# A new order of the pieces on four engines, and the values' bias moved to the split of the attention result

## The edit

1. The lists of pieces of the four engines get a new order. The order in which loads are issued stays.
2. `y_high` is cut in two: `y_high` keeps the products with g0's high part and waits for that alone, `y_mixed` has those with its low part.
3. The two halves of x^T of b = 0 have a semaphore each.
4. `const_row` and its helpers go. `out_hi` and `out_lo` add the values' bias, which is constant over a head's softmax, as they split the attention result.
5. `attn_out(b, c, d)` is cut by feature half d; the one for d = 0 no longer waits for the second half of the heads.
6. The warm-up matmuls read a zeroed tile that VectorE sets, and not the identity.
7. `x4_norm(0, 0)` on GpSimd has a semaphore of its own.

```diff
@@ scalar
+                if c == 0:                      # in adj_low_sum
+                    act.wait_ge(deg_s, NT)
...
             def xT_hi(b, d):
-                act.wait_ge(xt_in[b], 16 * (2 - b))
+                act.wait_ge(xt0_in[d] if b == 0 else xt1_in, 16)
...
-                copy(OT[b][:, H, gr, cq], ps[:, out_bank(m), cq]).then_inc(ot_h, 1)
+                nc.scalar.activation(OT[b][:, H, gr, cq], ps[:, out_bank(m), cq], ACT.Identity,
+                                     bias=cols[:, BV, gr:gr + 1]).then_inc(ot_h, 1)
+            row_sum(0)
             xT_hi(0, 0)
+            xT_hi(1, 0)
             xT_hi(0, 1)
+            adjacency(0)
             g0_hi()
+            adjacency(1)
             wv0_hi()
-            xT_hi(1, 0)
+            row_sum(1)
+            gate_weights("w4")
             y_hi(0, 0)
+            row_sum(2)
             y_hi(0, 1)
             xT_hi(1, 1)
...
@@ vector
-                TT(OT[b][:, L, gr, cq], ps[:, out_bank(m), cq], f32(OT[b][:, H, gr, cq]), ALU.subtract).then_inc(ot_l, 1)
+                STT(OT[b][:, L, gr, cq], ps[:, out_bank(m), cq], cols[:, BV, gr:gr + 1], f32(OT[b][:, H, gr, cq]),
+                    ALU.add, ALU.subtract).then_inc(ot_l, 1)
...
+            warm_operand()
+            adjacency_low(0)
             xT_lo(0, 0)
+            adjacency_low(1)
             g0_lo()
+            wv0_lo()
             xT_lo(0, 1)
-            wv0_lo()
             y_lo(0, 0)
+            bias_columns()
             y_lo(0, 1)
...
@@ tensor
             def y_high(b, d):
-                    pe.wait_ge(setup_l, 1)
+                    pe.wait_ge(setup_h, 1)
...
-                    mm(ps[:, 4 * b + 2 + q, :], w[:, L, d, c], HTS[b][:, H, d], start=False, stop=False)
+            def y_mixed(b, d):
+                if d == 0 and b == 0:
+                    pe.wait_ge(setup_l, 1)
+                for q in range(DT):
+                    c = slice(q * P, (q + 1) * P)
+                    mm(ps[:, 4 * b + 2 + q, :], W["g0"][:, L, d, c], HTS[b][:, H, d], start=False, stop=False)
...
-            def attn_out(b, c):
-                pe.wait_ge(ot_l, 4 * b + 3 + c)
+            def attn_out(b, c, d):
+                pe.wait_ge(ot_l, 4 * b + 2 * d + c + 1)
...
             values(7, 3)
-            attn_out(1, 0)
-            attn_out(1, 1)
+            attn_out(1, 1, 0)
+            attn_out(1, 1, 1)
```

More of the change, by code:

```diff
@@ L298, in store @@
                 for tiles in (half(0), half(1)) if b == 0 else (half(0), slice(2, 3), slice(3, 4)):
-                    sp.wait_ge(x4_r[b], tiles.stop)
+                    if b == 0 and tiles.start == 0:
+                        sp.wait_ge(x4_gp, 1)
+                    else:
+                        sp.wait_ge(x4_r[b], tiles.stop - (2 if b == 0 else 0))
                     settle(sp)
@@ L644, in out_hi @@
                 act.wait_ge(pv, m + 1)
-                copy(OT[b][:, H, gr, cq], ps[:, out_bank(m), cq]).then_inc(ot_h, 1)
+                nc.scalar.activation(OT[b][:, H, gr, cq], ps[:, out_bank(m), cq], ACT.Identity,
+                                     bias=cols[:, BV, gr:gr + 1]).then_inc(ot_h, 1)
+            row_sum(0)
             xT_hi(0, 0)
+            xT_hi(1, 0)
             xT_hi(0, 1)
+            adjacency(0)
             g0_hi()
+            adjacency(1)
             wv0_hi()
-            xT_hi(1, 0)
+            row_sum(1)
+            gate_weights("w4")
             y_hi(0, 0)
+            row_sum(2)
             y_hi(0, 1)
             xT_hi(1, 1)
+            row_sum(3)
+            adj_low_sum(0)
+            gate_weights("wd")
             values_hi(0, 0)
-            row_sum(0)
-            row_sum(1)
             values_hi(0, 1)
-            row_sum(2)
-            row_sum(3)
             rel_hi(0, 0)
+            direct_hi("wk")
+            w1_hi()
             rel_hi(0, 1)
+            gate_weights("u3")
             rel_squares(0, 0)
+            y_hi(1, 0)
             rel_squares(0, 1)
-            y_hi(1, 0)
+            adj_low_sum(1)
             y_hi(1, 1)
[L667 to L672, removed]
             centred_squares(0, 0, 0)
             centred_squares(0, 0, 1)
+            rel_hi(1, 0)
             x1s_hi(0, 0)
-            rel_hi(1, 0)
-            gate_weights("wd")
+            x1s_hi(0, 1)
             values_hi(1, 0)
+            values_hi(1, 1)
+            gate_weights("w5")
             rel_hi(1, 1)
-            x1s_hi(0, 1)
-            values_hi(1, 1)
-            gate_weights("u3")
+            t_hi(0, 0)
             rel_squares(1, 0)
             rel_squares(1, 1)
-            t_hi(0, 0)
-            gate_weights("w5")
             t_hi(0, 1)
@@ L707, in _ @@
             x2_hi(1, 0)
+            z_tanh(0, 0, 0)
+            z_tanh(0, 0, 1)
             x2_hi(1, 1)
+            hv_tanh(0, 0, 0)
+            hv_tanh(0, 0, 1)
             first_h(1, 0)
             first_h(1, 1)
[L711 to L714, removed]
+            a_hi(1, 0, 0)
             h_hi(0, 0, 0)
-            a_hi(1, 0, 0)
-            a_hi(1, 0, 1)
-            h_hi(0, 0, 1)
             hn_hi(0, 0, 0)
             hn_hi(0, 0, 1)
+            a_hi(1, 0, 1)
+            r_tanh(1, 0, 0)
+            r_tanh(1, 0, 1)
+            h_hi(0, 0, 1)
             a_hi(0, 1, 0)
             a_hi(0, 1, 1)
[L723 to L728, removed]
             r_tanh(0, 1, 0)
@@ L734, in _ @@
             hv_tanh(1, 0, 1)
+            h_hi(1, 0, 0)
+            hn_hi(1, 0, 0)
+            h_hi(1, 0, 1)
             z_tanh(0, 1, 0)
+            hn_hi(1, 0, 1)
+            hv_tanh(0, 1, 0)
+            direct_hi("wo")
+            hv_tanh(0, 1, 1)
             z_tanh(0, 1, 1)
[L737 to L746, removed]
             a_hi(1, 1, 0)
             a_hi(1, 1, 1)
+            h_hi(0, 1, 0)
+            r_tanh(1, 1, 0)
+            hn_hi(0, 1, 0)
+            r_tanh(1, 1, 1)
+            hn_hi(0, 1, 1)
+            z_tanh(1, 1, 0)
+            hv_tanh(1, 1, 0)
             a_hi(0, 2, 0)
+            h_hi(0, 1, 1)
             a_hi(0, 2, 1)
-            r_tanh(1, 1, 0)
-            r_tanh(1, 1, 1)
+            hv_tanh(1, 1, 1)
+            direct_hi("wq")
+            h_hi(1, 1, 0)
             r_tanh(0, 2, 0)
+            z_tanh(1, 1, 1)
             r_tanh(0, 2, 1)
[L755 to L758, removed]
+            hn_hi(1, 1, 0)
             z_tanh(0, 2, 0)
+            hn_hi(1, 1, 1)
             z_tanh(0, 2, 1)
-            h_hi(1, 1, 0)
+            hv_tanh(0, 2, 0)
             h_hi(1, 1, 1)
-            hv_tanh(0, 2, 0)
             hv_tanh(0, 2, 1)
-            hn_hi(1, 1, 0)
-            hn_hi(1, 1, 1)
             a_hi(1, 2, 0)
@@ L788, in _ @@
             exponential(5)
+            qk_hi(0, 2)
+            prob_copy(0)
+            qk_hi(0, 3)
             exponential(6)
             exponential(7)
-            prob_copy(0)
+            prob_copy(1)
+            v_copy(0, 0)
             exponential(8)
-            prob_copy(1)
+            prob_copy(2)
             exponential(9)
             exponential(10)
+            v_copy(0, 1)
+            prob_copy(3)
             x3T_hi(1, 0)
-            prob_copy(2)
             exponential(11)
@@ L818, in _ @@
             exponential(23)
+            prob_copy(9)
             exponential(24)
-            prob_copy(8)
-            out_hi(0)
             exponential(25)
+            prob_copy(10)
             qk_hi(1, 2)
-            prob_copy(9)
             exponential(26)
             exponential(27)
+            out_hi(1)
             exponential(28)
+            prob_copy(11)
             exponential(29)
-            prob_copy(10)
-            qk_hi(1, 3)
             exponential(30)
-            prob_copy(11)
             exponential(31)
+            prob_copy(12)
             exponential(32)
             exponential(33)
-            out_hi(1)
-            prob_copy(12)
-            v_copy(1, 0)
             prob_copy(13)
             exponential(34)
+            qk_hi(1, 3)
             exponential(35)
+            prob_copy(14)
             exponential(36)
-            prob_copy(14)
-            v_copy(1, 1)
-            exponential(37)
-            exponential(38)
-            prob_copy(15)
-            exponential(39)
-            out_hi(2)
-            prob_copy(16)
-            exponential(40)
-            exponential(41)
-            prob_copy(17)
-            exponential(42)
-            exponential(43)
-            prob_copy(18)
-            exponential(44)
+            exponential(37)
+            prob_copy(15)
+            exponential(38)
+            exponential(39)
+            prob_copy(16)
+            out_hi(2)
+            v_copy(1, 0)
+            exponential(40)
+            prob_copy(17)
+            exponential(41)
+            exponential(42)
+            prob_copy(18)
+            exponential(43)
+            exponential(44)
+            prob_copy(19)
+            v_copy(1, 1)
             exponential(45)
-            prob_copy(19)
```

(287 more changed lines are left out.)

367 lines of the change are left out of this document (159 added, 208 removed).

## The computation

```python
# 0: q = x Wq^T, k = x Wk^T, v = x Wv^T; rel = adj^T * (q k^T); rel /= norm(rel, axis=2)
x = layernorm(x + rel @ v)
# 1: symmetric degree normalization of adj
x = layernorm(x + norm_adj @ (x @ weight) + bias)
# 2: gated unit, 3 steps on h = x
a = adj @ h; z = sigmoid(W3 [a, a] + U3 h); r = sigmoid(W4 [a, a] + U3 h)
hv = tanh(W5 [a, a] + U5 (r * h)); h = (1 - z) * h + z * hv
x = layernorm(x + h)
# 3: attention, 8 heads of 32, masked by adj
out = softmax(q k^T / sqrt(32) + (1 - adj) * -1e9) @ v
x = layernorm(x + out @ Wo + bo)
```

## Where the time went without the edit

| what | value |
|---|---|
| median of 3 runs | 287.58 us (286.33 to 290.39) |
| profiled execution, slowest core | 285.6 us span |
| spans of the 8 cores | 283.6 to 285.6 us |
| PE busy | 269.7 us (94%), 1644 matmuls |
| DVE / ACT / POOL busy | 214.5 (75%) / 161.5 (57%) / 109.9 (38%) us |
| share of PE in the chain that ended last | 78% |

### Profiler output for the unedited kernel

How to read it: one execution, slowest core, us unless ns; L and a number is a source line. 1 busy time by engine, 2 the same in 40 slices (tenths; PEclk the granted TensorE clock), 3 DMA queues, 4 the chain that set the end, 5 groups by cost and what they waited for, 6 DMA issues and landing times.

```text
span 285.6 us, 4799 instructions; the slowest of 8 cores (283.6 to 285.6 us)
## 1 busy us (share of the span) xinstructions
PE 269.7 (94%) x1644; PEld 216.4 (76%) x1644; DVE 214.5 (75%) x512; ACT 161.5 (57%) x347; POOL 109.9 (38%) x137
## 2 busy tenths in 40 slices
PE   6999999889999999999999999998999999999990
PEld 6988877778888888887888877785777787666770
DVE  0376889979577649793375948989999969998774
ACT  1276876175347361472423612539898979998510
POOL 1015699825720057000000002005685555876631
PEclk9999999989999999999999999999899999999996
DMA  6999200000000000000000000058931743810022
GB/s 174 282 339 303 101 21 0 2 0 0 0 2 1 0 3 0 0 0 2 0 0 2 0 0 0 2 119 191 201 81 36 168 94 84 184 32 3 0 76 73
DMA packets 7944, 18.41 MB, mean 64 GB/s; under 512 B 1520, under 2 KB 1776, under 8 KB 7664
## 3 DMA queue, kind: packets, MB, share of 16 engines
q1 hardware_dynamic: 7920, 18.10, 24.5%
HBM read 8.66 MB, written 1.05 MB: 34 GB/s over the span
## 4 chain that ended last, share of the span: by engine, by line
PE 78%; DVE 9%; ACT 5%; issue 3%; DMA 2%; POOL 1%; POOLq 0%; DVEq 0%
PE ps L1496 15%; PE ps L1498 14%; PE ps L1497 14%; PE ps L1755 10%; PE ps L1519 9%; PE ps L1772 5%; PE ps L1743 5%; DMA sc<-in_w 2%; ACT sc L632 1%; DVE ra L1007 1%; PE ps L1692 1%; PE ps L1541 1%; DVE fa L1002 1%; PE ps L1547 1%; ACT fa L577 1%
## 5 line engine op out<-in xcount | busy, mean ns | idle before, releaser
L405 POOL TENSOR_SCALAR sc<-sc,rsum 128x512 f32<-128x512 f32 x64 | 43.4, 698 | 23.9 <-DVE rsum L1137 23.8
L344 POOL TENSOR_TENSOR rstd<-veps,mhalf 128x2 f32<-128x2 f32 x16 | 12.0, 753 | 103.5 <-DVE veps L1096 88.4
L632 ACT ACTIVATE sc<-sc,nmax 128x512 f32<-128x512 f32 x64 | 45.9, 721 | 0.9 <-DVE nmax L1131 0.8
L1131 DVE CUSTOM_DVE_ANT_0 sc<-ps,mask 128x512 f32<-128x512 f32 x64 | 42.0, 683 | 1.0 <-issue 0.4
L1755 PE MATMUL ps<-ident,sc 128*128 128x128 f32 x256 | 36.1, 280 | 0.7 <-ACT fa L639 0.6
L1755 PEld LDWEIGHTS ps<-ident,sc 128*128 128x128 f32 x256 | 29.5, 143 | 9.1 <-POOL sc L405 3.6
L987 DVE TENSOR_TENSOR ra<-ps,ra 128x512 fp32r<-128x512 f32 x20 | 13.6, 689 | 27.1 <-ACT ra L555 27.0
L1519 PE MATMUL ps<-adjT,ra 128*128 128x512 f32 x128 | 31.6, 399 | 0.6 <-DVE ra L1045 0.5
L1519 PEld LDWEIGHTS ps<-adjT,ra 128*128 128x128 f32 x128 | 23.7, 188 | 6.9 <-DVE ra L1045 1.0
L555 ACT CAST ra<-ps 128x512 fp32r<-128x512 f32 x20 | 11.5, 585 | 25.1 <-PE ps L1519 24.2
L1496 PE MATMUL ps<-ra 128*128 128x256 f32 (+2 forms) x56 | 19.3, 363 | 1.2 <-DVE nmax L1131 0.9
(11 more groups left out here) (197 smaller groups left out, 694.6 us busy)
## 6 DMA issues: line engine op xcount, KB each, us to landing
ra<-ra SPq DMA_DIRECT2D x32, 128.0 KB, 2.4
adjT<-ra SPq DMA_DIRECT2D x32, 128.0 KB, 2.4
sc<-in_w_T SPq DMA_DIRECT2D x3, 512.0 KB, 13.9
adj_n<-in_adj SPq DMA_DIRECT2D x1, 1024.0 KB, 9.9
fa<-in_x SPq DMA_DIRECT2D x2, 512.0 KB, 15.9
mask<-in_adj_T SPq DMA_DIRECT2D x1, 1024.0 KB, 17.8
mask<-in_qkv SPq DMA_DIRECT2D x1, 768.0 KB, 4.5
out<-xn SPq DMA_DIRECT2D x3, 256.0 KB, 2.0
```

The lines of the kernel that those rows point to most:

```text
L405: pool.tensor_scalar(SC[:, s % RING], SC[:, s % RING], rsum[:, s:s + 1], 1.0, ALU.mult, ALU.mult).then_inc(nrm, 1)
L632: nc.scalar.activation(SC[:, s % RING], SC[:, s % RING], ACT.Exp, bias=nmax[:, s:s + 1], scale=-1.0, accum_out=esum[:, s:s + 1]).then_inc( ...
L1131: nc.vector.tensor_tensor_reduce(out=SC[:, s % RING], in0=ps[:, scores_of(g) + u], in1=mask[:, 2 * pair + u], scale=-1.0, scalar=3.0e38, o ...
```

## Measured

Slower: a run takes 5.3% more time than it did.

The changed kernel takes 303.28 us (median of four runs, the lowest 302.91) against 287.64 us before (median of four runs too), or 15.6 us more. One of its four runs, at 318.1 us, was slow on one die alone; the ratio of 1.0528 (95% interval 1.0463 to 1.0593) leaves it out, and the median without it is 303.19 us.

What follows compares the result with a forecast made beforehand. The prediction took TensorE to bound the kernel before, so a late start is paid nearly in full: 287.6 us + 18.5 debit - 6 credit = 300 us, likely between 294 and 306.

Steps and rivals of the forecast that it cites:

- the gate: Start of layer 0: ScalarE's list delays g0_hi behind adj^T, the first product 15 us later; VectorE adds about 3 us.
- The debit: Late start of layer 0 up to the scores, including VectorE's delay and TensorE's lower clock: about 18.5 us lost.
- The cut of `y_high`: Layer 0: cutting y_high in two saves nothing, as g0's high part is itself the late one.
- The load: ScalarE's list ahead of g0_hi: adjacency(0) waits for adj^T, issued at 6.50 us and landing 17.8 us later, at 24.3.
- The credit: TensorE's idle and low-clock time, the constant row and the tail: about 10 us possible, 6 counted, as VectorE also bounds layer 3.
- clock term: Part of the debit: TensorE restarts at a lower granted clock after some 15 us idle, put at half a microsecond.

## Looking back

### Why the prediction of 300 us held, and where its steps were off

The changed kernel took 303.3 us, inside the range of 294 to 306 us. The direction and the cause were right; the terms of the sum and the reading of the gate were less so.

**Main cause, shown.** The new order puts pieces that wait for late loads ahead of the pieces that start layer 0, in the lists of two engines. Putting the first two layers back into the old order, with all else changed, took the kernel from 303.3 us to 287.1, the time of before. And moving just four adjacency pieces ahead in the kernel before took it from 287.3 to 307.5: its scores began 20.0 us later and its span ended 19.6 us later, so a late start is paid nearly in full, as forecast. An engine here can't pass over a piece whose semaphore isn't there: ScalarE stood from 2 to 11.8 us and again for 7.6 us until 22.82 us, while the product g0 that it had to cast had been finished since 8.2 us. The Trainium skill, "Perfetto Trace Analysis", section "Tensor Engine Instruction (MATMUL, LD_WEIGHTS)", calls ScalarE, VectorE and GpSimd strict FIFO, other than TensorE, whose execution queue has a limited reordering; this trace agrees for ScalarE and VectorE, where nothing passed the piece that waited.

**The debit: about 18.5 us.** Measured at the first product of the scores: 16.45 us before, 35.90 after, 19.5 us. Its parts were off in opposite directions, so that the sum came this close is partly luck. The first product with g0 came at 24.40 us, not near 26, since adj^T was issued at 6.30 us and landed 16.5 us later, and not 17.8 behind 6.50; that part was 13.7 us and not 15. The rest, from the first product to the scores, was to grow by 3 us for VectorE and by half a microsecond for the clock; it grew from 5.7 us to 11.5, by 5.8. Of these, 2.2 us are TensorE's wait for g0's low part from VectorE, near the 3. The other 3.6 us are the clock, the term that was sized too small: TensorE ran at 1.2 GHz from 24.4 to 34 us, and was busy for 9.3 us up to the scores, against 5.6 for the same work before. The biases ahead of y's second half cost no wait in the changed kernel, as they had landed by then.

**The gate: ScalarE's list holds it back, and VectorE adds a little.** This step failed. VectorE did add little to ScalarE's delay (2.2 us), but it isn't a small cause. With the two adjacency pieces moved behind g0's cast on ScalarE alone the kernel took 303.0 us, nothing gained: TensorE's 13.0 us wait for ScalarE became one of 4.5 us for ScalarE and one of 11.4 us for VectorE. VectorE's list is a full cause by itself, because y needs g0's low part and the low part of x^T too. That ScalarE's is one as well was not run; it is argued from the rows, since VectorE makes g0's low part from ScalarE's cast, which ran at 23.77 us.

**The cut of `y_high`: saves nothing.** Nearly so. Some 0.6 us at the scores is all that the runs leave for it: the kernel before with four adjacency pieces ahead, where `y_high` is not cut, began the scores at 36.46 us, and the changed kernel at 35.90: 0.6 us apart, with all other differences between the two kernels in it.

**The load: adjacency(0) waits for adj^T.** True as the last wait, but it hid others. With the four adjacency pieces late on both engines, the kernel still took 299.8 us: VectorE then waited 6.38 us in `bias_columns`, between the halves of y, for the last of three loads under one semaphore. With that piece and the gate weights' moved as well it took 294.4 us, and the last 7.3 us to 287.1 came with the old order of the rest of the two layers. What differs there in the traces is the wait for adj ahead of g0's cast (until 12.3 us) and the first masked scores, at 32.1 us against 20.3. TensorE's two longest waits in the 294.4 us kernel were 4.7 us for g0's cast and 2.7 us, at 32.2 us, for VectorE, which had the late pieces ahead. That these are the 7.3 us was not tried piece by piece.

**The credit: 6 us, of about 10 possible.** Between the scores and the end the changed kernel needs 264.9 us (300.8 - 35.9) against 269.2 (285.6 - 16.45): 4.3 us returned. The tail gives 2.5 of it by the two traces, more than the microsecond put down for it; with the old tail put back alone the kernel took 304.99 us, 1.7 us more. From the scores to layer 2 it was 1.7 us. One gap there even grew: TensorE waited 2.6 us for GpSimd's sum of squares, until 74 us, and the clock fell again behind it, so that matmuls of 256 columns took 0.41 us, against 0.28. Layers 2 and 3 up to the last values gave back only 0.1 us, of idle time and low clock that I had hoped would be closed.

The sum came out some 3 us low (19.5 - 4.3 = 15.2 in the traces, 15.6 in the timed runs, 12.5 forecast): 1.0 us by the debit, with its clock term too small, and 1.7 by a credit counted from idle time that the new order didn't close. The gate read as one engine's cost the sum nothing, as both lists were wrong in the changed kernel. It would have misled a repair, which by that reading gives back some 13 us and gave none.

**Open.** What the new order of layers 2 and 3 is worth with a good start isn't settled. The kernel with the old first layers equals the one before, but has 5.7 us of waits at the seam of the two orders.

### What to carry to other kernels

Write beside each wait on a load when that load lands, and read down each engine's list: the running maximum of those times is the earliest start of everything below. Do it for every engine that feeds the critical product: with one list mended and the other not, nothing was gained (303.0 us). A small piece (six operations on 128x2 words) blocks as hard as a large one, and where several loads share a semaphore it waits for the last, even one that it doesn't read. After a wait is removed, look for the one beneath it: the longest wait was 13.0 us, and moving the four adjacency pieces behind it gave 3.5.

### What the runs showed of the hardware that was not expected

VectorE and GpSimd took turns. In the changed kernel GpSimd's sum of two 128x512 tiles, from 24.05 us on, took 2.27 us, and VectorE's subtraction of 128x512, from 25.10 on, took 1.78 us:

```profile
22.83 1.27 POOL L382 TENSOR_TENSOR sc<-sc 128x512 f32<-128x512 f32 x1
24.05 2.27 POOL L386 TENSOR_TENSOR sc<-sc 128x512 f32<-128x512 f32 x1
```

With the adjacency pieces moved away, the same two instructions no longer met and took 1.27 and 0.69 us. About a microsecond was added to each, as much as the other engine's operation lasts: VectorE's until 25.1, GpSimd's until 26.3, VectorE's next until 26.9. The Trainium skill, "SBUF — State Buffer", section "SBUF: two separate sides", says that a VectorE operation with two inputs in SBUF and a GpSimd operation that reads SBUF share one pair of ports, which whichever starts first locks for its whole instruction; this trace agrees.

The clock stayed low for long after one stall: TensorE had nothing to do from 11.4 to 24.4 us, and was granted 0.50 for the 9.6 us that followed, in which it was busy for 7.41 us and waited once more, for 2.2 us.
